# Norms in the one-hot matrices, a third tile of each block fetched row by row, and recut stages between two graph layers

### What is the reference?

```python
# x (50000, 16); src, dst (850000,), sorted by dst; W1, W2 (8, 16, 16)
def _L0_gnn_ref(x, W, Bv, src, dst, edge_types):       # 6250 nodes x 8 channels, 5 types
    xr = x.reshape(Nn, IN_, -1)
    msg = jnp.einsum('eoi,eib->eob', W[edge_types - 1], xr[src])
    y = jax.ops.segment_sum(msg, dst, num_segments=Nn)
    yb = jax.ops.segment_sum(Bv[edge_types - 1], dst, num_segments=Nn)
    return (y + yb[:, :, None]).reshape(Nn * OUT_, -1)

def rgcn_conv(x, src, dst, edge_type, W, root, bias):  # 8 relations
    x_src = x[src]
    msg = sum of where(edge_type == r, x_src @ W[r], 0) over r
    cnt = zeros((num_nodes, 8)).at[dst, edge_type].add(1.0)
    norm = 1.0 / jnp.maximum(cnt[dst, edge_type], 1.0)
    agg = jax.ops.segment_sum(msg * norm[:, None], dst, num_segments=num_nodes)
    return agg + x @ root + bias

x = _layernorm(x + _L0_gnn_ref(x, W, Bv, src, dst, edge_type_6))
h = jax.nn.relu(rgcn_conv(x, src, dst, edge_type_8, W1, root1, b1))
h = jax.nn.log_softmax(rgcn_conv(h, src, dst, edge_type_8, W2, root2, b2), axis=1)
return _layernorm(x + h)
```

### What was edited?

The third tile from the end of each block is also fetched row by row, and the rows are split 64 to 64. ScalarE only waits for the rows and counts them as usable. VectorE makes each one-hot matrix by an operation of its own that compares and multiplies by the norm of the step's tile. The first layer norm is done in seven parts among the tiles of the table, x is loaded into the accumulator of the first sum, and bias and root are put into the accumulators ahead of the sums.

```diff
-HAND = 2
-BY_HAND = [2] * RING
-SP_ROWS = 70
+HAND = 3
+BY_HAND = [3] * RING
+SP_ROWS = 64
...
-def fetch_rows(eng, nc, out, table, numbers, landed):
-    count = numbers.shape[1]
-    for n in range(0, count, LOADED):
-        z = min(n + LOADED, count)
+def fetch_rows(eng, nc, cells, table, numbers, landed):
+    for n in range(0, len(cells), LOADED):
+        z = min(n + LOADED, len(cells))
         _, nums = nc.values_load_multi_w_load_instructions(numbers[:, n:z], engines=[eng.engine])
-        for j, v in enumerate(nums):
-            eng.dma_start(out[n + j:n + j + 1, :].bitcast(U8),
-                          table[bass.ds(v, FEAT * 4)].rearrange("(a f) -> a f", a=1)).then_inc(landed, 16)
+        for cell, v in zip(cells[n:z], nums):
+            eng.dma_start(cell.bitcast(U8), table[bass.ds(v, FEAT * 4)].rearrange("(a f) -> a f", a=1)
+                          ).then_inc(landed, 16)
+
+def load_numbers(eng, nc, ap, top):
+    _, values = nc.values_load_multi_w_load_instructions(ap, engines=[eng.engine])
+    return [v.with_bounds(min_val=0, max_val=top) for v in values]
...
# stage_layer, SyncE (ScalarE likewise, from SP_ROWS to P)
-                for t in range(BY_HAND[b]):
-                    fetch_rows(sp, nc, rows[0:SP_ROWS, (b + 1) * SPAN - BY_HAND[b] + t, :], table_bytes,
-                               env.sp_nums[:, b, t, :], sp_rows[b])
+                cells = [rows[e:e + 1, t, :] for t in range((b + 1) * SPAN - BY_HAND[b], (b + 1) * SPAN)
+                         for e in range(SP_ROWS)]
+                fetch_rows(sp, nc, cells, table_bytes, env.sp_nums[:, b, :], sp_rows[b])
...
# stage_layer, ScalarE
-                for j in range(u * UNIT, u * UNIT + count):
-                    at = rows[:, b * SPAN + j, :]
-                    last = nc.scalar.activation(at, at, ACT.Copy,
-                                                scale=env.big0[:, bass.ds((i * RING + b) * SPAN + j, 1)])
-                last.then_inc(scaled, 1)
+                act.sem_inc(usable, 1)
...
# stage_layer, VectorE
-                    local = env.local[:, bass.ds(m * SPAN + g * GROUP, GROUP)]
-                    nc.vector.tensor_tensor(hot[:, g % 2, :, :], lane_ps.unsqueeze(1).to_broadcast([P, GROUP, P]),
-                                            local.unsqueeze(2).to_broadcast([P, GROUP, P]), ALU.is_equal
-                                            ).then_inc(hot_ready, 1)
+                    tiles = load_numbers(dve, nc, env.tile_nums[0:1, bass.ds(m * SPAN + g * GROUP, GROUP)],
+                                         TILES - 1)
+                    for j, t in enumerate(tiles):
+                        last = nc.vector.tensor_scalar(hot[:, g % 2, j, :], lane_ps,
+                                                       local[:, bass.ds(m * SPAN + g * GROUP + j, 1)],
+                                                       env.big0[:, bass.ds(t, 1)], ALU.is_equal, ALU.mult)
+                    last.then_inc(hot_ready, 1)
...
-            nc.vector.tensor_tensor(root, root, bias_in[:, :].unsqueeze(1).to_broadcast([P, CH * WINS0, FEAT]),
-                                    ALU.add).then_inc(bias_added, 1)
...
-            nc.vector.tensor_tensor(nodes, nodes, root, ALU.add).then_inc(bias_added, 1)
...
# stage_x1, VectorE
-            layer_norm(nc, st, x_sb[:, :, :].rearrange("p t (o b) -> p (t o) b", b=FEAT),
-                       layer0.rearrange("p t (o b) -> p (t o) b", b=FEAT), mean[:, :], var[:, :], slots, root)
...
+            start(0)
+            end(0)
+            for t in range(WINS0):
+                c = t // TPW + 1
+                if t % TPW == 1 and c < SETS:
+                    start(c)
+                if t % TPW == 4 and c < SETS:
+                    end(c)
+                tb.dve_tile(dve, t)
```

More of the change, by code:

```diff
@@ L64 @@
 PARTS = 8
-EARLY = 8
+EARLY = 2
+IDX1_AFTER = 5
 TPW = 7
@@ L242, in _ @@
             load_list(sp, typ8, env.type8, type8_in)
[L244 to L247, removed]
             sp.wait_ge(tables_ready, 1)
-            for to, frm in ((env.step_d, step_v), (env.step0_d, step_v0)):
+            for to, frm in ((env.step_d, step_v), (env.step0_d, step_v0), (env.tile_d, tile_v)):
                 sp.dma_start(to.rearrange("(p j) -> p j", j=SPAN), frm[0:SPANS, :]).then_inc(tables_out, 16)
@@ L255, in _ @@
             sp.dma_start(env.need_d.rearrange("(p j) -> p j", j=UNITS), need[0:SPANS, :]).then_inc(tables_out, 16)
-            sp.wait_ge(tables_out, 96)
-            for to, frm in ((env.steps, env.step_d), (env.steps0, env.step0_d), (env.firsts, env.first_d),
+            sp.wait_ge(tables_out, 112)
+            for to, frm in ((env.steps, env.step_d), (env.steps0, env.step0_d), (env.tile_nums, env.tile_d), (env.firsts, env.first_d),
                             (env.firsts0, env.first0_d), (env.gate_w, env.gate_d), (env.needs, env.need_d)):
@@ L313, in read @@
                 nc.scalar.copy(out[:, t % 2, 512:width], mul_ps[t % 2][:, 1, 0:width - 512]).then_inc(read_out, 1)
+                act.wait_ge(read_out, t + 1)
+                rows = TAIL0 if t == WINS0 - 1 else P
+                act.dma_start(table0[t * P:t * P + rows, :], out[0:rows, t % 2, :]).then_inc(stored[t % 2], 16)
             def turned_lists(to, done, a, z):
@@ L334, in _ @@
             turned_lists(typ6, 0, 6, batches)
-            for b in range(3, PARTS):
+            for b in range(3, IDX1_AFTER):
                 local_slots(b)
             act.wait_ge(idx1_ready, 1)
-            turned_lists(typ8, batches, 0, batches)
+            for b in range(IDX1_AFTER, PARTS):
+                a = (b - IDX1_AFTER) * 5
+                turned_lists(typ8, batches, a, min(a + 5, batches))
+                local_slots(b)
             act.wait_ge(wide_read, 2 * batches)
@@ L400, in _ @@
             turn_lists(idx0_ready, 0, 6, batches)
-            for b in range(3, PARTS):
+            for b in range(3, IDX1_AFTER):
                 local_slots(b)
-            turn_lists(idx1_ready, batches, 0, batches)
+            for b in range(IDX1_AFTER, PARTS):
+                a = (b - IDX1_AFTER) * 5
+                turn_lists(idx1_ready, batches, a, min(a + 5, batches))
+                local_slots(b)
         @block.vector
@@ L515, in _ @@
             for b in range(PARTS):
+                if b == IDX1_AFTER:
+                    dve.wait_ge(wide_turned, batches)
+                    dve.wait_ge(type8_in, 48)
+                    st(nc.vector.scalar_tensor_tensor(flat[:, :], src[:, :], float(RELS), typ8[:, :],
+                                                      ALU.mult, ALU.add))
+                    st.wait()
+                    dve.sem_inc(idx1_ready, 1)
                 dve.wait_ge(got_in[b], 16 * part)
@@ L522, in _, with stage_sum0 @@
                 dve.sem_inc(got_ready, 1)
[L524 to L531, removed]
+def stage_sum0(nc, env, parts):
     with ExitStack() as ctx:
         s = Scope(nc, ctx, "s0")
+        weights = Weights(nc, env, s, *parts)
         rows = s.sb("rows", [P, RTILES0, ROW0])
@@ L579, in _ @@
         def _(act):
+            weights.load(act)
+            act.wait_ge(zeroed, 1)
+            load_x(act, env, env.acc0, x_in)
             def body(b, turn, k):
@@ L597, in body @@
                         pe.wait_ge(arrived, need)
-                    _, where = nc.values_load_multi_w_load_instructions(
-                        env.steps0[0:1, bass.ds(k * SPAN0 + g * GROUP, GROUP)], engines=[pe.engine],
-                        min_val=0, max_val=RTILES0 * GROUP - 1)
+                    where = load_numbers(pe, nc, env.steps0[0:1, bass.ds(k * SPAN0 + g * GROUP, GROUP)],
+                                         RTILES0 * GROUP - 1)
                     pe.wait_ge(hot_ready, k * per + g + 1)
@@ L615, in _ @@
         def _(dve):
+            for b in range(RING0):
+                nc.vector.memset(rows[:, b * SPAN0:(b + 1) * SPAN0, :], 0.0).then_inc(start, 1)
             nc.vector.memset(zero[:, :], 0.0)
[L617 to L620, removed]
+            nc.vector.memset(env.acc0[:, WINS0 - 1:, :], 0.0).then_inc(zeroed, 1)
+            nc.vector.tensor_copy(iota_ps[:, 0:P], env.lane_id[:, :]).then_inc(start, 1)
+            dve.wait_ge(start, RING0 + 1)
+            weights.make_mix(dve)
+            dve.wait_ge(x_in, 32)
             dve.sem_inc(added, 2)
@@ L624, in add @@
                 def add(g):
-                    first = dve.value_load(env.firsts0[0:1, bass.ds(k * per + g, 1)], min_val=0, max_val=WINS0)
+                    first, = load_numbers(dve, nc, env.firsts0[0:1, bass.ds(k * per + g, 1)], WINS0)
                     at = env.acc0[:, bass.ds(first, GROUP), :]
@@ L656, in layer_norm, with layer_norm_end, __init__, load @@
     st.wait()
-    act_root()
+def layer_norm_end(nc, st, x, var, slots):
     st(nc.vector.reciprocal(var, var))
     st.wait()
-    st(nc.vector.tensor_tensor(x, x, stat(var), ALU.mult))
```

(193 more changed lines are left out.)

42 lines of the change are left out of this document (17 added, 25 removed).

### What did one profiled run look like?

How to read it: one execution, slowest core, us unless ns; L and a number is a source line. 1 busy time by engine, 2 the same in 40 slices (tenths; PEclk the granted TensorE clock), 3 DMA queues, 4 the chain that set the end, 5 groups by cost and what they waited for, 6 DMA issues and landing times. The chain is left out here.

```text
span 18205.4 us, 309881 instructions
## 1 busy us (share of the span) xinstructions
PE 9751.6 (54%) x33299; PEld 7846.5 (43%) x33300; DVE 3706.6 (20%) x4254; ACT 2923.7 (16%) x13734; POOL 13099.2 (72%) x13775
## 2 busy tenths in 40 slices
PE   5443166665555555555556066665555555555554
PEld 2332055554444444444444055554444444444443
DVE  4225811111111111111112011111111111111113
ACT  2001111111111111111111111111111111111111
POOL 3773777777777777777774777777777777777774
PEclk8556555555555555555556555555555555555555
DMA  3223100000000000000002100000000000000001
GB/s 105 53 53 101 13 8 8 8 8 8 8 8 8 8 8 8 8 8 8 8 7 62 15 8 8 8 8 8 8 8 8 8 8 8 8 8 8 8 7 11
DMA packets 805736, 303.69 MB, mean 17 GB/s; under 512 B 504069, under 2 KB 773883, under 8 KB 803473
## 3 DMA queue, kind: packets, MB, share of 16 engines
q0 software_dynamic: 441536, 164.46, 8.2%
q1 hardware_dynamic: 314717, 126.79, 3.0%
q10 hardware_dynamic: 48198, 1.71, 0.1%
HBM read 207.94 MB, written 87.28 MB: 16 GB/s over the span
## 5 line engine op out<-in xcount | busy, mean ns | idle before, releaser
L127 POOL DMA_INDIRECT l_rows<-table,l_idx x12870 | 12229.0, 950 | 4395.0 <-issue 3925.7
L1182 PE MATMUL l_ps<-l_rows,l_hot 128*128 x28160 | 8329.4, 376 | 1008.5 <-issue 642.6
L1182 PEld LDWEIGHTS l_ps<-l_rows,l_hot 128*128 128x128 f32 x28160 | 7052.3, 311 | 2430.4 <-issue 1016.2
L1138 ACT ACTIVATE l_rows<-l_rows,all_big 128x16 f32<-128x16 f32 x13282 | 2679.6, 293 | 12964.4 <-issue 10885.4
L1179 PE MATMUL l_ps<-l_zero 1*128 1x128 bf16 x1760 | 457.4, 260 | 5937.8 <-issue 3402.2
L1210 DVE TENSOR_TENSOR all_big<-all_big,l_ps 128x128 f32 x1760 | 506.4, 288 | 13139.4 <-PE l_ps L1182 13139.4
L1179 PEld LDWEIGHTS l_ps<-l_zero 1*128 1x128 bf16 x1760 | 174.2, 99 | 6076.5 <-issue 3375.0
L1216 DVE TENSOR_TENSOR l_hot<-l_ps,all_local 128x1024 f32<-128x1024 f32 x1760 | 2125.6, 1218 | 50.4 <-issue 49.7
L127 POOL DMA_INDIRECT s_rows<-table,s_idx x832 | 785.0, 944 | 319.5 <-issue 253.2
L604 PE MATMUL s_ps<-s_zero 1*128 1x512 bf16 x224 | 100.9, 545 | 623.5 <-issue 573.7
L607 PEld LDWEIGHTS s_ps<-s_rows,s_hot 128*128 128x128 f32 x1792 | 379.4, 321 | 82.2 <-issue 82.0
(11 more groups left out here) (185 smaller groups left out, 1570.1 us busy)
## 6 DMA issues: line engine op xcount, KB each, us to landing
l_rows<-table SPq DMA_DIRECT2D x28840, 0.1 KB
l_rows<-table ACTq DMA_DIRECT2D x23896, 0.1 KB
l_rows<-table,l_idx POOLq DMA_INDIRECT x12870, 2.4
table<-midt_out SPq DMA_DIRECT2D x49, 512.0 KB, 3.3
table<-x1t_out SPq DMA_DIRECT2D x48, 512.0 KB
table<-ed_out SPq DMA_DIRECT2D x48, 320.0 KB
s_rows<-table,s_idx POOLq DMA_INDIRECT x832, 2.5
idx_d<-ed_typ SPq DMA_DIRECT2D x2, 3328.0 KB
```

Of the source, the lines that this page charges most:

```text
L127: pool.indirect_dma_start(out=out[:, j, :], out_offset=None, in_=table, in_offset=bass.IndirectOffsetOnAxis(ap=idx[:, j:j + 1], axis=0)).t ...
L1138: last = nc.scalar.activation(at, at, ACT.Copy, scale=env.big0[:, bass.ds((i * RING + b) * SPAN + j, 1)])
L1182: last = nc.tensor.matmul(sums[g % 2][:, bass.ds((v % GROUP) * FEAT, FEAT)], hot[:, g % 2, j, :], rows[:, bass.ds(v // GROUP, 1), :].rearr ...
```

### How long did it take before?

| what | us |
|---|---|
| median of 3 runs | 18182.18 |
| profiled execution, device time | 18207.2 |
| its span | 18205.4 |
| PE busy | 9751.6 (54%) |
| PE weight loads busy | 7846.5 (43%) |
| VectorE busy | 3706.6 (20%) |
| ScalarE busy | 2923.7 (16%) |
| GpSimd busy | 13099.2 (72%) |
| GpSimd gathers of the two layers, busy / idle before them | 12229.0 / 4395.0 |

### What happened to the run time?

Slower: a run takes 7.3% more time than it did.

The changed kernel takes 19489.02 us (median of four runs, 19482.01 to 19552.61) against 18181.3 for the kernel before: a ratio of 1.0732, 95% interval 1.0706 to 1.0757. It is slower by about 1310 us. The profiled execution took 19552.61 us with a span of 19550.8.

A forecast was written before the change was run, and what follows sets the result against it. The prediction took single-row issue on SyncE and ScalarE to bound both layers, at 90 us a block: 18182 + 2600 - 150, about 20600 us. Range 18400 to 21500 us; slower 0.84, faster 0.14, within 0.2% 0.02.

The forecast's parts named there:

- GpSimd's pace of 77.4 us a block, and 76.2 with 61 gathers: Both layers: 62 gathers of 1.249 us make 77.4 us a block; one fewer gives 76.2, 260 us less over 208 blocks.
- Row issue as the new limit: Both layers: SyncE and ScalarE, issuing 192 single-row transfers a block each, need 86 to 93 us, more than GpSimd.
- 90 us a block: Block time taken for both layers, from 86 to 93 us for SyncE and 89 for ScalarE; 12.6 us over 77.4.
- 2600 us for the layers: Added time in both layers: 12.6 us a block over 77.4, on 206 blocks.
- VectorE off the path: Layers: eight one-hot operations a group take perhaps 4 us with number loads, within the 9.1 us a group has.
- 150 us from the stages around the layers: Saving of about 150 us: norm before the first table overlapped, x loaded earlier, bias and root additions off layer ends.
- The way to the other side, pauses hidden and GpSimd in front: Layers: SyncE's pauses overlap its transfers, GpSimd keeps the pace at 76.2 us a block, giving 17770 us; faster had 0.14.

### Why was the prediction right about the side and too high?

The main cause of the slowdown is the third tile of each block that SyncE and ScalarE fetch row by row. With two tiles instead of three and everything else of the change kept, the kernel took 18050 us instead of 19489. With 192 rows a block each, both issuing engines need longer for a block than GpSimd's 61 gathers, 76.2 us: SyncE 79.8 us and ScalarE 85.0 in the steady stretch. ScalarE, the slower, sets the pace, where GpSimd set it before with 77.4.

Most of ScalarE's 85.0 us is issue: 75.1 us lie between the first row of a block and its last. The other 9.9 are the loading of numbers and the wait until the block's rows have landed. The company of the other engines makes up about 9 us of the 85.0: alone at the end of the second layer ScalarE put 834 rows through in 330 us, 76.0 us a block.

- **GpSimd's pace of 77.4 us a block, and 76.2 with 61 gathers:** right as its own cost. The mean stayed 943 ns, and it was idle ahead of the second layer for 827 us (199 before), having outrun the rows.
- **Row issue as the new limit:** right, and it gave the side. The prediction took it for each engine's own time, and the larger part of it is. ScalarE can issue 192 rows in 77.3 us while SyncE sends only 64 a block, and that kernel took 18066 us. It needs 85.0 when SyncE sends 192 too.
- **90 us a block:** the term that was mis-sized. It had 81 to 88 us for SyncE's rows, by how far the pauses between batches grow, and 89 for ScalarE's. From first row to last they took 74.1 and 75.1 us. ScalarE's block came to 85.0 all the same, through the 9.9 us behind its last row; the prediction had no term for its wait until rows have landed, so that 89 lies near 85.0 is in part luck. The third tile cost 1439 us, 7.0 us on each of 206 blocks, where the prediction had 12.6. The whole slowdown was 1308 us, where some 2420 were forecast. The pauses of the kernel before were no good measure: loading 32 numbers took SyncE up to 6.9 us there and 2.0 to 2.5 in the changed kernel.
- **2600 us for the layers:** 720 and 725 us measured, with what the ends of the layers gave back already in it.
- **VectorE off the path:** right. Made eight at a time as before, without the norms, the one-hot matrices left the time at 19524 us, although the new form keeps VectorE busy 2.6 us a group instead of 1.2 (4.4 with its number loads, where the prediction had 4).
- **150 us from the stages around the layers:** about right. The first layer began 99.9 us earlier, and the kernel with only two tiles by hand took 0.9888 of the time before (interval 0.9815 to 0.9961), some 130 to 190 us less.
- **The way to the other side, pauses hidden and GpSimd in front:** did not happen. Taking five of six number loads away gave 19060 us, not the 17790 expected of it: single transfers of SyncE then stood up to 12.3 us in issue, and ScalarE stood 20.2 us between two blocks until rows had landed.

Of the 1439 us, some 400 come from ScalarE's wait for its own last rows (470, if each time is set against that of the kernel before on its chip): with it put one block later both engines needed 82.1 us a block and the kernel took 19080 us. What is left is a second limit just below. That kernel passed 18710 rows in 4000 us, one in 0.214 us, and the one with the row numbers loaded once 18653, although between its waits it issued one in 0.16. In the latter the limit is behind the issue. The changed kernel passed 18660, but with ScalarE's waits in that number: away from the loads of the lists it passed one in 0.198 us over 56 us, so that it gets the same average is in part chance. The long transfers of SyncE stand right behind the loads of the lists of row numbers in all three kernels; whether the lists or the rows take the time there stays open.

The Trainium skill, page "DMA: Bandwidth & Descriptors", section "Rules for kernel authors", says that transfers issued from several engines run on the same 16 DMA engines and that spreading them saves only the time of issuing. The trace agrees where the row numbers were loaded once: two engines that could issue a row every 0.16 us together got one through in 0.214. Where the time behind the issue is spent was not tried.

### What carries over to other kernels?

Moving work from the slowest queue to idle ones pays only while each of these still finishes its share within the time that the slowest needs for a block. Measure a block of each with all of them running, waits for landing included, and compare the longest with the block to be relieved: here 85.0 us against 77.4. Look at the longest issue of a transfer beside the usual one: with the row numbers loaded once, SyncE still issued at its usual 225 ns, but single transfers stood up to 12.3 us, and the limit was behind the issue. Split such a change: here 1% of gain was hidden under 8% of loss, and one constant separates them.

### What did the runs show of the hardware?

- ScalarE's 192 single-row transfers a block, with their number loads and waits, took 76.0 us alone, 77.3 beside GpSimd's gathers and 64 rows of SyncE, and 85.0 beside 192 of SyncE. GpSimd's gathers landed later as well: median 2.4 us in the kernel before, 3.3 in the changed one.
- With the numbers loaded once a block, the two engines got one row through in 0.214 us over 4000 us, where each could issue one in 0.32. The wait showed in different places: SyncE's longest issue was 12.3 us and ScalarE's 0.5, but ScalarE stood 20.2 us between two blocks.
- Loading 32 row numbers into registers took SyncE 2.0 to 2.5 us in the changed kernel, yet up to 6.9 us in the kernel before, with fewer rows and the same batches of 32. Why it was longer there is open.
